# A four-layer attention and expert kernel: the second layer's mask moved from GpSimd to VectorE, in parts, and a new order of VectorE's work in the expert loop

### Which function is being tuned?

```python
x = x + L0_xattn(ctx, ctx, layernorm(x))        # one head, no mask
# L0 experts: every token goes through all eight
g = einsum('bsh,ehf->ebsf', x, w_gate)
u = einsum('bsh,ehf->ebsf', x, w_up)
h = silu(g) * u
expert_out = einsum('ebsf,efh->ebsh', h, w_down)
out = einsum('ebsh,bse->bsh', expert_out, cw)   # cw: router weights
...
# L1 attention
scores = scores + log(cell_mask) + log(seq_mask)[:, None, :]
p_attn = softmax(scores)
...
```

### What was edited?

seq_mask is loaded as it is, on 32 partitions. VectorE makes the parts of the mask: in layer 0's attention at the end of each slot the 480 columns of one turn of the cell mask (two instructions), and after the last slot the two of seq_mask on 32 partitions. ScalarE takes the logarithm of seq_mask on 32 x 120 instead of 128 x 3840. GpSimd keeps one addition on 32 x 120. Its result is stored to DRAM and loaded again to all 128 partitions while the experts run, and the large store that blanks the table of layer 2 is issued behind that. VectorE adds the two masks in two instructions of 480 columns per turn, in units 18 and 26 of the expert loop. In the expert loop VectorE now makes the product h of unit t ahead of the low half of unit t-1, not behind it.

```diff
 def mask_loads(c, eng):
     eng.dma_start(c.wide[:, 3840:7680], c.ins["cell_mask"]).then_inc(c.wide_in, 16)
-    eng.dma_start(c.wide[:, 7680:11520], c.ins["seq_mask"].partition_broadcast(S)).then_inc(c.wide_in, 16)
+    eng.dma_start(c.seq_mask[:, :], c.ins["seq_mask"].rearrange("o (b k) -> (o b) k", k=KEYS)).then_inc(c.wide_in, 16)
...
-        @block.gpsimd
-        def _(pool):
-            if not masked:
-                masks_for_layer1(c, pool, seq_shut)
...
                         nc.vector.bn_stats(c.stats6[:, bass.ds(at, 1), :], c.X[:, bass.ds(at, 1), :])
+                    if not masked:
+                        mask_for_layer1(c, dve, last)
 
             slots(dve, slot, norm)
+            if not masked:
+                seq_mask_for_layer1(c, dve)
...
-    nc.gpsimd.tensor_scalar(shut, cell, 0.0, -1e30, ALU.is_le, ALU.mult).then_inc(c.masks_made, 1)
-    nc.gpsimd.tensor_scalar(seq_shut[:, :], seq, 0.0, -1e30, ALU.is_le, ALU.mult).then_inc(c.masks_made, 1)
-    pool.wait_ge(c.masks_made, 2)
-    nc.gpsimd.tensor_tensor(shut, shut, seq_shut[:, :], ALU.add).then_inc(c.masks_made, 1)
-    nc.gpsimd.tensor_scalar(cell, cell, least, None, ALU.max).then_inc(c.masks_made, 1)
-    nc.gpsimd.tensor_scalar(seq, seq, least, None, ALU.max).then_inc(c.masks_made, 1)
...
-    nc.gpsimd.tensor_tensor(cell, cell, seq, ALU.add).then_inc(sem, 1)
-    pool.wait_ge(sem, 1)
-    nc.gpsimd.tensor_tensor(shut, shut, cell, ALU.add).then_inc(sem, 1)
+def mask_for_layer1(c, dve, turn):
+
+    v, part = c.nc.vector, bass.ds(turn * (QUAD * KEYS), QUAD * KEYS)
+    shut, cell = c.wide[:, 0:3840], c.wide[:, 3840:7680]
+    dve.wait_ge(c.wide_in, 32)
+    v.tensor_scalar(shut[:, part], cell[:, part], 0.0, MINUS_INFINITY, ALU.is_le, ALU.mult).then_inc(c.masks_made, 1)
+    wait_apart(dve, c.masks_made, turn * 2 + 1, c.apart)
+    v.tensor_scalar(cell[:, part], cell[:, part], LEAST, None, ALU.max).then_inc(c.masks_made, 1)
+
+def seq_mask_for_layer1(c, dve):
+
+    v = c.nc.vector
+    v.tensor_scalar(c.seq_shut[:, :], c.seq_mask[:, :], 0.0, MINUS_INFINITY, ALU.is_le, ALU.mult).then_inc(c.masks_made, 1)
+    dve.wait_ge(c.masks_made, 2 * TURNS + 1)
+    v.tensor_scalar(c.seq_mask[:, :], c.seq_mask[:, :], LEAST, None, ALU.max).then_inc(c.masks_made, 1)
+
+def seq_mask_spread(c, sp, added):
+
+    sp.wait_ge(added, 1)
+    sp.dma_start(c.seq_log, c.seq_mask[:, :]).then_inc(c.seq_in, 16)
+    sp.wait_ge(c.seq_in, 16)
+    sp.dma_start(c.wide[:, 7680:11520], c.seq_log.rearrange("b k -> (b k)").unsqueeze(0).partition_broadcast(S)
+                 ).then_inc(c.seq_in, 16)
...
-                    act.wait_ge(c.masks_made, 5)
+                    act.wait_ge(c.masks_made, 2 * TURNS + 2)
+                    nc.scalar.activation(c.seq_mask[:, :], c.seq_mask[:, :], ACT.Ln).then_inc(c.masks_logged, 1)
                     nc.scalar.activation(c.wide[:, 3840:7680], c.wide[:, 3840:7680], ACT.Ln).then_inc(c.masks_logged, 1)
-                    nc.scalar.activation(c.wide[:, 7680:11520], c.wide[:, 7680:11520], ACT.Ln).then_inc(c.masks_logged, 1)
...
+        MASK_STEPS = (18, 26)
...
                 @block.gpsimd
                 def _(pool):
-                    masks_for_layer1_end(c, pool, sem("masks_end"))
+                    pool.wait_ge(c.masks_logged, 2)
+                    nc.gpsimd.tensor_tensor(c.seq_mask[:, :], c.seq_mask[:, :], c.seq_shut[:, :], ALU.add).then_inc(seq_added, 1)
+
+                @block.sync
+                def _(sp):
+                    seq_mask_spread(c, sp, seq_added)
+                    blank_table(c, sp)
...
                     for t in range(turn.steps):
-                        u = t - 1
-                        if turn.runs(u):
-                            dve.wait_ge(h_high.sem, turn.at(h_high, u))
-                            nc.vector.scalar_tensor_tensor(out=H[:, u % 2, 1, :], in0=h[:, u % 2, :], scalar=H_UP,
-                                                           in1=H[:, u % 2, 0, :], op0=ALU.mult, op1=ALU.subtract
-                                                           ).then_inc(h_low.sem, 1)
                         if turn.runs(t) and not second:
                             dve.wait_ge(acted.sem, turn.at(acted, t))
                             dve.wait_ge(upped.sem, turn.at(upped, t))
...
                                                            scalar=1 / (X_UP * W_UP), in1=act_out[:, t % 2, :],
                                                            op0=ALU.mult, op1=ALU.mult).then_inc(h_made.sem, 1)
+                        u = t - 1
+                        if turn.runs(u):
+                            dve.wait_ge(h_high.sem, turn.at(h_high, u))
+                            nc.vector.scalar_tensor_tensor(out=H[:, u % 2, 1, :], in0=h[:, u % 2, :], scalar=H_UP,
+                                                           in1=H[:, u % 2, 0, :], op0=ALU.mult, op1=ALU.subtract
+                                                           ).then_inc(h_low.sem, 1)
+                        if not second and t in MASK_STEPS and turn.runs(t):
+                            part, which = bass.ds(turn.i * (QUAD * KEYS), QUAD * KEYS), MASK_STEPS.index(t)
+                            shut, more = c.wide[:, 0:3840], c.wide[:, 3840 * (which + 1):3840 * (which + 2)]
+                            if which:
+                                dve.wait_ge(c.seq_in, 32)
+                                wait_apart(dve, mask_added.sem, mask_added.at(turn.i, 0), c.apart)
+                            nc.vector.tensor_tensor(shut[:, part], shut[:, part], more[:, part], ALU.add
+                                                    ).then_inc(mask_added.sem, 1)
```

More of the change, by code:

```diff
@@ L119, in __init__ @@
         self.masks_logged = ctx.enter_context(nc.semaphore("masks_logged"))
+        self.seq_mask, self.seq_shut = self.wide[0:B, 11776:11776 + KEYS], self.wide[0:B, 12032:12032 + KEYS]
+        self.seq_in = ctx.enter_context(nc.semaphore("seq_in"))
+        self.seq_log = nc.dram_tensor("seq_log", (B, KEYS), F32).ap()
     def w(self, name, rows=128):
@@ L271, in later_loads, with blank_table @@
                   ).then_inc(c.by_key_in, 16)
+def blank_table(c, eng):
     eng.wait_ge(c.blank_made, 2)
@@ L305, in one_head @@
         log_mask = c.wide[:, 0:B * KEYS]
-        seq_shut = None if masked else sb("seq_shut", [S, B * KEYS])
         shifted, rooted = sem("shifted"), sem("rooted")
@@ L548, in _ @@
             slots(pe, slot)
[L551 to L556, removed]
-    nc.gpsimd.tensor_scalar(shut, cell, 0.0, -1e30, ALU.is_le, ALU.mult).then_inc(c.masks_made, 1)
-    nc.gpsimd.tensor_scalar(seq_shut[:, :], seq, 0.0, -1e30, ALU.is_le, ALU.mult).then_inc(c.masks_made, 1)
-    pool.wait_ge(c.masks_made, 2)
-    nc.gpsimd.tensor_tensor(shut, shut, seq_shut[:, :], ALU.add).then_inc(c.masks_made, 1)
-    nc.gpsimd.tensor_scalar(cell, cell, least, None, ALU.max).then_inc(c.masks_made, 1)
-    nc.gpsimd.tensor_scalar(seq, seq, least, None, ALU.max).then_inc(c.masks_made, 1)
[L565 to L569, removed]
-    nc.gpsimd.tensor_tensor(cell, cell, seq, ALU.add).then_inc(sem, 1)
-    pool.wait_ge(sem, 1)
-    nc.gpsimd.tensor_tensor(shut, shut, cell, ALU.add).then_inc(sem, 1)
+LEAST, MINUS_INFINITY = 2.0 ** -63, -1e30
+def mask_for_layer1(c, dve, turn):
[16 more added lines that the diff above has]
+                 ).then_inc(c.seq_in, 16)
 def split_layout(c, second):
@@ L823, in experts @@
             if not second:
+                seq_added, mask_added = sem("seq_added"), Tally(sem("mask_added"), 2)
                 @block.gpsimd
                 def _(pool):
-                    masks_for_layer1_end(c, pool, sem("masks_end"))
+                    pool.wait_ge(c.masks_logged, 2)
[4 more added lines that the diff above has]
+                    blank_table(c, sp)
             @block.scalar
@@ L1784, in _ @@
             if mask:
-                sp.wait_ge(c.wide_in, 32)
+                sp.wait_ge(c.seq_in, 32)
                 if mask == "pairs":
```

### What does the profiler show before the change?

How to read it: one execution, slowest core, us unless ns; L and a number is a source line. 1 busy time by engine, 2 the same in 40 slices (tenths; PEclk the granted TensorE clock), 3 DMA queues, 4 the chain that set the end, 5 groups by cost and what they waited for, 6 DMA issues and landing times. The chain is left out here.

```text
span 2184.2 us, 48647 instructions
## 1 busy us (share of the span) xinstructions
PE 1624.9 (74%) x16958; PEld 1031.7 (47%) x16958; DVE 1578.0 (72%) x3639; ACT 1191.6 (55%) x2291; POOL 230.7 (11%) x176
## 2 busy tenths in 40 slices
PE   3675999999999774800599987998409938999556
PEld 2453655555555452300356654665308825666323
DVE  6867777777777655788677767997629967666678
ACT  1345555555555332592377765776308935666376
POOL 4503000000000000000000000000565630000000
PEclk8776999999999785855799987999559979999855
DMA  6249400000000110000100300000012230000000
GB/s 231 64 90 194 69 1 0 0 0 0 0 0 0 32 41 0 0 0 0 41 16 11 88 2 2 2 2 3 31 58 67 80 110 11 11 11 7 1 11 29
DMA packets 75006, 72.05 MB, mean 33 GB/s; under 512 B 8588, under 2 KB 65806, under 8 KB 74327
## 3 DMA queue, kind: packets, MB, share of 16 engines
q1 hardware_dynamic: 70007, 57.39, 11.0%
q0 software_dynamic: 4544, 8.47, 1.2%
q10 hardware_dynamic: 288, 3.93, 0.4%
HBM read 42.04 MB, written 28.64 MB: 32 GB/s over the span
## 5 line engine op out<-in xcount | busy, mean ns | idle before, releaser
L902 PE MATMUL banks<-E_XT,arena 128*128 (+1 forms) x1536 | 376.8, 382 | 10.9 <-ACTq L830 10.9
L840 ACT ACTIVATE E_H<-E_h 128x512 f16<-128x512 f32 x256 | 161.2, 630 | 258.2 <-DVE E_h L874 256.7
L866 DVE SCALAR_TENSOR_TENSOR E_H<-E_h,E_H 128x512 f16<-128x512 f32 x256 | 186.9, 730 | 134.6 <-ACT E_H L840 134.6
L922 PEld LDWEIGHTS banks<-arena,E_H 128*128 128x128 f16 x3072 | 179.0, 98 | 114.2 <-DVE E_H L866 86.0
L922 PE MATMUL banks<-arena,E_H 128*128 128x128 f16 x3072 | 215.5, 220 | 22.9 <-DVE E_H L866 19.4
L902 PEld LDWEIGHTS banks<-E_XT,arena 128*128 128x128 f16 x1536 | 140.8, 98 | 134.6 <-ACTq L830 11.0
L1943 DVE TENSOR_REDUCE X_neg_max<-banks 128x8 f32<-128x960 f32 x128 | 148.0, 1156 | 46.6 <-PE banks L2117 46.2
L874 DVE SCALAR_TENSOR_TENSOR E_h<-banks,E_act_out 128x512 f32<-128x512 f32 x256 | 174.8, 683 | 7.1 <-PE banks L902 7.1
L849 ACT ACTIVATE E_act_out<-banks 128x512 f32<-128x512 f32 x256 | 148.1, 578 | 0.1
L1598 PE MATMUL banks<-wide,G_WT 128*128 (+1 forms) x48 | 24.0, 644 | 121.1 <-DVE wide L1494 121.1
L1857 ACT ACTIVATE X_PT<-banks 120x1024 f32<-120x1024 f32 x64 | 65.5, 1024 | 56.8 <-PE banks L2136 56.8
(11 more groups left out here) (405 smaller groups left out, 3896.0 us busy)
## 6 DMA issues: line engine op xcount, KB each, us to landing
by_expert<-wide SPq DMA_DIRECT2D x1, 16770.0 KB, 93.5
E_xt<-by_expert SPq DMA_DIRECT2D x39, 130.0 KB, 2.2
wide<-results SPq DMA_DIRECT2D x8, 512.0 KB, 4.9
L_ctxT<-in_ctxT SPq DMA_DIRECT2D x16, 240.0 KB, 2.8
X_ctxT<-in_ctxT SPq DMA_DIRECT2D x16, 240.0 KB, 2.6
X<-in_x SPq DMA_DIRECT2D x4, 512.0 KB, 5.2
arena<-in_L_ffn_w_gate SPq DMA_DIRECT2D x8, 256.0 KB, 2.8
arena<-in_L_ffn_w_up SPq DMA_DIRECT2D x8, 256.0 KB, 3.7
```

The lines of the kernel that those rows point to most:

```text
L840: nc.scalar.activation(H[:, u % 2, 0, :], h[:, u % 2, :], ACT.Copy, scale=H_UP).then_inc(h_high.sem, 1)
L866: nc.vector.scalar_tensor_tensor(out=H[:, u % 2, 1, :], in0=h[:, u % 2, :], scalar=H_UP, in1=H[:, u % 2, 0, :], op0=ALU.mult, op1=ALU.subtract
L902: last = nc.tensor.matmul(bank[:, :], W[:, e, w_part, at:at + 128], XT[:, x_part, bass.ds(turn.i * TOK, TOK)], start=(k == 0), stop=(k == 2))
L922: last = nc.tensor.matmul(c.bank[6 + e % 2][:, b * D:(b + 1) * D], H[:, u % 2, h_part, b * S:(b + 1) * S], W[:, e % E, w_part, D_COLS + f ...
```

### How fast was the old version?

| what | value |
|---|---|
| profiled execution, its own time | 2186.03 us |
| its span | 2184.2 us |
| TensorE busy | 1624.9 us (74%) |
| VectorE busy | 1578.0 us (72%) |
| ScalarE busy | 1191.6 us (55%) |
| GpSimd busy | 230.7 us (11%) |
| 40 to 80 us: VectorE busy, instructions | 39.68 us, 16 |
| 40 to 80 us: GpSimd busy, instructions | 39.84 us, 5 |
| 40 to 80 us: TensorE busy, granted clock | 9.44 us, 0.50 |
| 400 to 600 us (expert loop): TensorE busy, granted clock | 195.06 us, 1.00 |
| expert loop, mean of one: product h, high half, low half, activation | 683, 630, 730, 578 ns |
| expert loop: four adds to X, every fourth unit | 1.12 us |

### Did it help?

The kernel now needs 2.8% less time.

The changed kernel takes 2129.5 us (median; 2126.6 to 2134.3) where the kernel before takes 2191.9 us: a ratio of 0.9716, with a 95% interval of 0.9691 to 0.9742. The forecast was 2132 us.

A forecast was written before the change was run, and what follows sets the result against it. The prediction took a chain (h, high half, low half, next h), not TensorE, to bound the expert loop. Its terms, -42 + 6 - 3 - 8 - 14 = -61 us, led from 2193 to 2132 us, range 2116 to 2149.

The forecast's parts named there:

- the new order: Expert loop: product h ahead of the low half cuts an expert from 8.2 to 8.0 us, 14 us over 64 experts.
- the first attention: Layer 0's attention: 42 us go as VectorE is no longer held up, about 6 us of mask work are added.
- the start of the loop: Start of the expert loop: two low halves of 4.47 and 7.39 us return to 0.69; counted as 8 us.
- VectorE is held up while GpSimd works: Layer 0's attention: without GpSimd's large tiles turn 2's row maximum starts near 44 us, not 86.40; 42 us go.
- The mask work on VectorE: Layer 0's attention: two instructions of 480 columns, 0.4 to 0.5 us each, seven times on the loop, add about 6 us.
- The stage that splits weights and tokens: Stage of the split: ends 3 us earlier, since the second large logarithm, 3.39 us, nearly vanishes.
- The sixteen additions of the masks in the expert loop: Expert loop: the sixteen mask additions mostly fall into VectorE's gap; no term in the sum.
- The rivals: Expert loop: mask wait behind slow stores, or late down products, gives about 2220 us (slower by over 1%: 0.02); likelier, 2146 us.
- The likelier miss: Expert loop: the new order gains nothing, time 2146 us; no separate chance given.

### Why the time came out as forecast, and which steps were off

The kernel became 62.4 us faster, from 2191.9 to 2129.5 us; the stretches below are read from the two profiled executions, whose spans differ by 56.6. The main cause is that GpSimd's seven instructions on 128 x 3840 tiles are gone: five of them held VectorE up in layer 0's attention, which now ends 40.1 us earlier, and two at the start of the expert loop, where 11.1 us more are gained up to the fifth product. With only the mask part of the change the kernel took 2147.1 us, against 2196.8 on the same chip. The second cause is the new order in the expert loop, 21.7 us; with only the order changed the kernel took 2172.8 us, and the loop gained 21.3. Against both stands a loss of 18.1 us in layer 1's attention. The forecast of 2132 us did not have it. That it came so close is in part luck: it took the new order 7.7 us, the first attention 4.1 us and the start of the loop 3.1 us too small.

- **VectorE is held up while GpSimd works: right, and well sized.** The forecast was that the row maximum of the third turn (turn 2) comes 42 us earlier, and it came 46.4 us earlier. The two slots up to it were taken at 11 and 8.5 us, and took 6.9 and 9.4. Not all of it is VectorE's being held: up to the four normalisations ahead of the hold (33.62 us before, 28.12 after) 5.5 us are gained, and from there on 40.9. In the kernel before, the keys of turn 1 came late,

```profile
31.60 0.66 DVE L433 COPY L_kT<-banks 128x480 f32<-128x480 f32 x1 [3.61 <-PE banks L519]
```

and TensorE in turn had waited 4.59 us for the load of the context. The load of the sequence mask to all partitions, 1920 KB in the same stretch, is 15 KB in the changed kernel; that this made the context late is likely, but no run shows it alone. Nor is every VectorE instruction held. The kernel before:

```profile
57.82 8.27 POOL L560 TENSOR_TENSOR wide<-wide,L_seq_shut 128x3840 f32<-128x3840 f32 x1
58.48 7.64 DVE L452 TENSOR_SCALAR L_neg_max<-L_greatest 128x4 f32<-128x4 f32 x1
...
66.07 9.90 POOL L561 TENSOR_SCALAR wide<-wide 128x3840 f32<-128x3840 f32 x1
...
66.96 0.99 DVE L461 BATCH_NORM_STATS2 stats<-X  x4 [0.25 <-DVE X L456]
...
67.87 0.16 DVE L422 RECIPROCAL L_rcp<-L_sums 128x4 f32<-128x4 f32 x1
68.06 7.12 DVE L424 TENSOR_TENSOR L_Pn<-L_P,L_rcp 128x480 f32<-128x480 f32 x1
```

The statistics and the reciprocal take their usual 0.99 and 0.16 us beside a GpSimd instruction; the multiplication of two tiles takes 7.12 instead of 0.66.

- **Why it happened: the forecast spoke of GpSimd's large tiles, and the runs show that the size counts beside the amount.** With the same mask made on GpSimd in sixteen instructions of 480 columns, VectorE was held for 0.31 and 0.42 us in two cases that the timeline shows, layer 0's attention ended at 94.4 us, and the kernel took 2112.1 us. With four instructions of 1920 columns, the same work, it ended at 110.5 us (2137.1 us): so the size alone is worth 16.1 us. In the kernel before, with tiles of 3840, it ended at 140.8, but there GpSimd also had more to do, 54.4 us in five instructions against 23.5 in four, because it made the sequence mask on all partitions. For the cell mask it would have been enough to cut it up. That it also went to VectorE costs 6.3 us: the attention ends at 100.7 us instead of 94.4. (Of the 17.4 us between 2129.5 and 2112.1 the larger part is layer 1's attention, 120.6 against 106.9 us.)
- **How long one instruction holds the other.** The Trainium skill, page "SBUF — State Buffer", section "SBUF: two separate sides", describes a port pair that GpSimd shares with VectorE's instructions in a two-port mode or with two inputs in SBUF, and says that whoever starts first has it for the whole instruction. With 3840 and 1920 columns an instruction on 4 columns agrees: it ended at 66.12 us where GpSimd's ended at 66.09, and at 45.13 where GpSimd's ended at 45.11. With 480 columns it does not: it ended 0.80 us before a GpSimd instruction of 1.41 us. The multiplication of two tiles ended 0.79, 1.00 and 0.73 us before GpSimd's instruction at 3840, 1920 and 480 columns. The measurement decides. For the multiplication a last part of about a microsecond holds nobody, whatever the size of GpSimd's instruction, and this may be why small parts hold so little; the instruction on 4 columns fits it at 480 columns only, and no run tests it.

- **The mask work on VectorE: right.** 6 us were forecast for two instructions of 480 columns in each of seven slots. They take 0.39 and 0.41 us, and a slot grew by about 0.8: the six from the third turn's addition to X to the last took 58.5 us instead of 53.6. From turn 2's row maximum to the end the lead falls by 6.3 us; the 1.4 beyond these 4.9 are another thing: in the kernel before TensorE was done, and the addition to X followed the row maximum after 0.81 us, not after 2.27. The sixteen additions of the masks in the expert loop were forecast to fall mostly into VectorE's gaps, and cost nothing: with the mask part alone the loop took 522.1 us from its fifth product to its last, with them, and 522.3 before, without.

- **The stage that splits weights and tokens: 3 us forecast, 1.8 measured.** The logarithm of 3.39 us is all but gone (0.30 us), but after the last addition of the attention four mask instructions are left on VectorE, from 102.37 to 103.69 us. This 1.3 us was not in the sum.

- **The start of the expert loop: 8 us forecast, 11.1 measured.** Low halves of 4.47 and 7.39 us are 0.68 again, which is 10.5 us by itself; the forecast had these two rows and counted 8.

- **The new order: right in its mechanism, too small in its size.** The chain of a unit was product, high half, low half, and is product, high half, activation: 1.88 us instead of 1.99, as forecast. The size was 14 us (the forecast's own 8.2 less 8.0 us over 64 experts give 12.8) because TensorE's work, taken as 1.92 us, was put in as a floor of each unit, beside 2.3 us for the unit with the adds. Four units took 8.20 us before and take 7.86 now, less than the 8.0 assumed. TensorE goes on while VectorE makes its adds, so the two limits hold for four units together and not for each. In the changed kernel TensorE starts a unit's gate matmuls every 1.97 us, without a gap,

```profile
341.69 1.46 PE L930 MATMUL banks<-E_XT,arena 128*128 x6
...
343.65 1.46 PE L930 MATMUL banks<-E_XT,arena 128*128 x6
...
345.62 1.46 PE L930 MATMUL banks<-E_XT,arena 128*128 x6
```

while VectorE's units take 1.86 to 1.88 us and the one with the adds 2.24. From 350 to 400 us TensorE was busy 50.00 of 50.00 us (the ends of matmuls are modelled in the profile, but their starts are evenly spaced too). So a unit is 1.965 us of TensorE work (12 units took 23.58 us), not 1.92, and the loop has come to TensorE's limit: 4 x 1.965 = 7.86, about the same as VectorE's chain, 3 x 1.88 + 2.24 = 7.88 us. A shorter chain on VectorE alone would gain no more here.

- **The missing step: the clock of TensorE in layer 1's attention, 18.1 us.** The forecast took everything behind the expert loop as unchanged. That attention took 102.5 us from the last product of the experts in the kernel before and 120.6 in the changed one, at a granted clock of 0.73 and 0.51. The matmuls are the same 288. The addition to X waits 6.07 to 6.09 us for TensorE in six slots in a row, where in the kernel before four of the slots had a wait of 2.87 to 2.89. With one matmul more per slot, whose result nothing reads, the clock was 0.83, the attention took 97.1 us, and the whole kernel 2109.2 us: so the clock is what it lost by, and more work for TensorE raises it there. The Trainium skill, page "TensorE: Matmul & The Clock Gate", section "What's actually happening", says that the clock follows how busy TensorE has been; this run agrees, but the fall from 0.73 to 0.51 with the same matmuls is not explained by it.

- **The rivals did not come.** The forecast feared 2220 us if VectorE waited in the expert loop for the sequence mask, which goes to DRAM and back, behind slow stores, or if the down products came late by 0.35 us a unit. The mask landed about 8 us after its issue at 154.5 us, ahead of the store of 16.8 MB, and no wait for it shows in the loop; TensorE had no gap in the usual unit. The likelier miss, that the new order gains nothing (2146 us), is refuted by its 21.7 us.

What stays open is why the same attention code falls to one clock or another. The stretch took 102.5 us in the kernel before, 109.6 with only the new order, 106.9 and 113.1 with the mask in eight and in two parts on GpSimd, 120.6 in the changed kernel and 120.0 with only its mask part. The lowest clocks go with the mask made on VectorE some 600 us earlier, and no wait or instruction links the two. A start 4.2 us later left the clock where it was. Each kernel has one profile, so a part of this may be the variation between executions. The kernel with only the mask part took 2140.4 and 2141.3 us at a mean clock of 0.853 and 0.852, and 2152.9 and 2160.0 us at 0.841 and 0.839: the same code, and a spread as large as the loss. That the change itself lowers the clock is therefore not shown.

### What carries over to other kernels?

If VectorE shows long busy times on few columns while GpSimd is busy, look at the size of GpSimd's instructions before moving the work: here the cell mask's instructions in parts of 480 columns hardly held VectorE, which then had no mask work of its own either. In a loop whose bound is a chain over two engines, put ahead what the chain needs next, and behind it what only a less tight engine needs; when the next engine has no gap left, its work is the new bound, over a whole round of the loop and not in each unit. In a stage where TensorE idles a little in every slot, its clock is a cost of its own, 18.1 us here, that can be another in the next kernel or the next execution: read the granted clock of every such stage, before and after, and of more than one execution.

### What did the runs show of the hardware that was not expected?

- A GpSimd tensor_scalar on 128 x 480 float32 takes 1.4 to 1.9 us (0.39 and 0.41 us on VectorE) and held VectorE for only 0.31 and 0.42 us in the two cases shown. On 128 x 1920 (5.0 to 6.7 us) and 128 x 3840 (9.9 to 13.2 us, a tensor_tensor 8.3) VectorE's instruction on 4 columns was held to its end; the multiplication of two tiles ended 1.00 and 0.79 us before GpSimd's instruction.
- Beside a GpSimd instruction of 9.90 us VectorE's statistics took 0.99 us for four and a reciprocal 0.16, as without it, while a multiplication of two tiles took 7.12 us instead of 0.66.
- TensorE stayed at a granted clock of 0.50 from 702 to 802 us, through most of layer 1's attention and past its end, though it was busy 90.6 of 116 us in that attention. With one matmul added per slot the clock was 0.83 and the stretch 23.5 us shorter.
- The same kernel can run at different mean clocks: 2140.4 us at 0.853 and 2160.0 us at 0.839.
